# Attention probabilities laid by head pairs and transposed as whole squares, in a two-layer vision tower

## The chip, the cores and the metric

The kernel runs on one NeuronCore of a Trainium2 chip. The metric is device time in microseconds (us) of one execution. Five engines work side by side: PE (TensorE, matmuls; its weight loads are shown as PEld), DVE (VectorE), ACT (ScalarE), POOL (GpSimd) and SP (SyncE, which here issues DMAs). They meet at semaphores only.

## The reference

32 images of 112x112x3 become 49 tokens of width 192 each. Two layers follow. Cut to what the change touches:

```python
# layer 0, second half: mixture-of-heads attention, 12 heads of 64, gated per token and head
q, k = layernorm(q), layernorm(k)
attn = softmax(einsum('bhqd,bhkd->bhqk', q * 64**-0.5, k))
o = einsum('bhqk,bhkd->bhqd', attn, v)
masked_gates = concatenate([w0[..., 0:1] * shared_gates, w0[..., 1:2] * routed_gates], -1)  # [b, n, 12]
o = (masked_gates[..., None] * o).reshape(B, N, 768) @ proj_w + proj_b
# layer 1, first half: latent attention, 12 heads of 16; 17 context tokens see context only, 32 see all
attn_lat = softmax(einsum('bid,bkd->bik', q_lat, kv));  attn_ctx = softmax(einsum('bid,bkd->bik', q_ctx, kv_ctx))
out = concat(merge(attn_ctx @ lkv_ctx) @ Wo_ctx, merge(attn_lat @ lkv) @ Wo_lat)
```

Ahead of the first lies the patch embedding and a retention layer, behind the second a mixture of 16 experts with 2 per token. All is float32.

## The kernel before

A tile is two images, 98 tokens; a round works on two tiles (`hf` 0 and 1). There are 16 tiles and 8 rounds. A round is a software pipeline of three pairs of tiles: `b0, b1` (this pair: the heads attention of layer 0), `a0, a1` (the next pair: embedding and retention) and `c0, c1` (the pair before: latent attention and router of layer 1). Round 0 has no `c`, rounds 1 to 6 are one loop body, the last round is straight code with its own order. Then the expert part follows, some 190 us.

The order of each engine's work is written out by hand in four functions named `round_` and `last`, one pair per engine; nothing plans it. Each step waits on named semaphores and raises one when done.

An attention of one tile runs so (line numbers of the profile). `s` (heads) or `s1` (latent) makes 24 score products of 49x49 on PE, one per head and image (L699); image 0 lands in rows 0 to 48 of the PSUM buffer, image 1 in rows 64 to 112, a head in 49 columns. DVE takes each row's maximum (L1633) and adds its negative on the way into `pr` or `pr1` (L1638). ACT takes exp in place (L1162). In the heads attention DVE then sums the rows (L1659), inverts (L1663), multiplies by the gates (L1668) and weighs the probabilities (`weigh`, L1673). `turn_p` or `turn_p1` transposes on PE: 24 matmuls of 49x49 against the identity (L709), again by head and image. ACT copies the result from PSUM into `pT` or `pT1` (L1136). `pv` (L829) or `pv1` (L878) multiplies by the values, 24 products per tile. Both attentions' PSUM buffers are `PS[hf]` and `PS[2 + hf]`.

The gates of a pair come from `gate(i, 0)` to `gate(i, 7)` on DVE, small steps scattered through the round. The last (L1777) writes `gates`, one row per token of the pair's image, one column per head. Each `gate` step but the first waits for the step before it.

On PE the round's order around the change is: `s1(c0)`, `turn_qk1(c1)`, `k(b1)`, `s1(c1)`, `turn_p1(c0)`, `v(b0)`, `turn_p1(c1)`, `pv1(c0)`, `v(b1)`, `turn_om(c0)`, `pv1(c1)`; later, from `v0_(a0)` on, which waits for the router's `below_top(c0)` on DVE (semaphore `rlg`): `turn_p(b0)`, `s0(a1)`, `v0_(a1)`, `pv(b0)`, `turn_p(b1)`, `o0(a0)`, `ranks`, `o0(a1)`, `pv(b1)`, `proj(b0)`, `proj(b1)`. `below_top` stands on DVE behind `row_sums(b0)`, `gate(i, 7)`, `top(c0)`, `inverse(b0)`, `top(c1)`, `chosen(c0)`, `gated(b0)` and `chosen(c1)`.

Of the kernel before, what the change touches and what calls it, by code (L numbers as in the profile page):

```python
# [9 lines left out]
N_TOK = GRID * GRID  # L10
# [94 lines left out]
def vit_tower(nc, a, out):  # L105
# [3 lines left out]
    with ctx:  # L109
# [81 lines left out]
        pr1 = sb("pr1", [128, 2, 768])  # L191
        pT1 = sb("pT1", [128, 2, 2 * HEADS])
        ropa, ropb = pr1[0:G, :, 0:2 * D], pr1[0:G, :, 2 * D:4 * D]
# [12 lines left out]
        gden = sb("gden", [G, 2, 2])  # L206
        gates = sb("gates", [G, 2, H0])

        rmx = sb("rmx", [P, 2, 8])
# [372 lines left out]

        def at0(hd):

            return 6 * (hd % 2) + hd // 2

        def at1(hd):

            return 6 * (hd % 2) + 3 * (hd // 2 % 2) + hd // 4

# [83 lines left out]
        def _(pe):  # L674
# [18 lines left out]

            def score(ps, hf, q, k, r0, r1, c0, place, alone):

                for i in range(2):
                    t0 = c0 + 64 * i
                    c1 = place // 6 * BANK + place % 6 * N_TOK
                    mm = pe.matmul(ps[rows_of_image(i), c1:c1 + N_TOK], q[r0:r1, hf, t0:t0 + N_TOK], k[r0:r1, hf, t0:t0 + N_TOK],  # L699
                                   start=alone, stop=True, skip_group_check=True)  # L700
                return mm

            def turned_heads(ps, src, hf):

                for n in range(6):
                    for b in range(2):
                        for i in range(2):
# [98 lines left out]
            def s(hf, t1):  # L806
                pe.wait_ge(S["qT"], t1)
                wait_apart(pe, S["kT"], t1)
                for hd in range(H0):
                    r0 = HD0 * (hd % 2)  # L810
                    mm = score(PS[hf], hf, qT, kT, r0, r0 + HD0, hd // 2 * G, at0(hd), True)
                mm.then_inc(S["psum_s"], 1)

            def turn_p(hf, t1):
                wait_apart(pe, S["pn"], t1)
                turned_heads(PS[hf], pr, hf).then_inc(S["psum_pT"], 1)

            def turn_p1(hf, t1):
                wait_apart(pe, S["ex1"], t1)
                turned_heads(PS[2 + hf], pr1, hf).then_inc(S["psum_p1T"], 1)  # L820

            def pv(hf, t1):
                pe.wait_ge(S["v"], t1)
                wait_apart(pe, S["pT"], t1)
                for m in range(6):
                    for i in range(2):
                        for b in range(2):
                            hd, r = 2 * m + b, rows_of_image(i)
                            mm = pe.matmul(PS[hf][64 * b:64 * b + HD0, i * BANK + m * N_TOK:i * BANK + (m + 1) * N_TOK],  # L829
                                           v_img[r, hf, hd * HD0:(hd + 1) * HD0], pT[r, hf, at0(hd) * N_TOK:(at0(hd) + 1) * N_TOK],  # L830
                                           start=True, stop=True, skip_group_check=True)
                mm.then_inc(S["psum_pv"], 1)
# [18 lines left out]
            def s1(hf, t1):  # L851
# [9 lines left out]
                for g in range(2):  # L861
                    if g:
                        pe.wait_ge(S["psum_s1a"], t1)
                    for j in range(3):
                        for b in range(2):
                            hd = 4 * j + 2 * g + b
                            r0 = PAD1 * (hd % 4)
                            mm = score(ps, hf, qT1, kT1, r0, r0 + PAD1, j * G, at1(hd), False)
                    mm.then_inc(S["psum_s1b" if g else "psum_s1a"], 1)

            def pv1(hf, t1):
                pe.wait_ge(S["v1"], t1)
                wait_apart(pe, S["p1T"], t1)
                w = HD1 + 1
                for hd in range(H1):
                    for i in range(2):
                        r = rows_of_image(i)
                        mm = pe.matmul(PS[2 + hf][r, hd * w:(hd + 1) * w], pT1[r, hf, at1(hd) * N_TOK:(at1(hd) + 1) * N_TOK],  # L878
                                       v1_aug[r, hf, hd * w:(hd + 1) * w], start=True, stop=True, skip_group_check=True)
# [244 lines left out]
        def _(act):  # L1124
# [34 lines left out]
            def expo(buf, ready, done, hf, t1):  # L1159
                act.wait_ge(S[ready], t1)  # L1160
                x = buf[0:G, hf, 0:2 * HEADS]
# [368 lines left out]
        def _(dve):  # L1530
            dve.memset(xn[1][:, :, D - 1:D], 1.0)
            dve.memset(xnT[1][:, :, :], 0.0)
            dve.memset(xnT[2][:, :, :], 0.0).then_inc(s_center, 1)
            dve.wait_ge(s_center, 1)
# [100 lines left out]
            def shifted(ps, buf, nm_buf, nm, done, hf, t1):  # L1635
                dve.wait_ge(S[nm], t1)
                for b in range(2):
                    mm = dve.tensor_tensor(v3(buf[0:G, hf, b * HEADS:(b + 1) * HEADS], 6), per_head(ps)[:, b, :, :],  # L1638
                                           nm_buf[:, hf, 6 * b:6 * b + 6].unsqueeze(2).broadcast_to([G, 6, N_TOK]), ALU.add)
# [13 lines left out]

            def heads(hf):
                return v3(pr[0:G, hf, 0:2 * HEADS], H0)

            def row_sums(hf, t1):
                dve.wait_ge(S["ex"], t1)
                dve.tensor_reduce(fac[:, hf, :], heads(hf), AX.X, ALU.add).then_inc(S["fac"], 1)  # L1659

# [4 lines left out]
            def gated(i, hf, t1):  # L1665
                dve.wait_ge(S["gates"], i + 1)
                dve.wait_ge(S["fac"], 3 * t1 - 1)
                dve.tensor_tensor(v3(fac[:, hf, :], 2), v3(fac[:, hf, :], 2), gates[:, hf, :].rearrange("p (m b) -> p b m", b=2),  # L1668
                                  ALU.mult).then_inc(S["fac"], 1)

            def weigh(hf, t1):
                dve.wait_ge(S["fac"], 3 * t1)
                dve.tensor_tensor(heads(hf), heads(hf), fac[:, hf, :].unsqueeze(2).broadcast_to([G, H0, N_TOK]), ALU.mult)\  # L1673
                    .then_inc(S["pn"], 1)
# [64 lines left out]

            GS = 8  # L1740

            def gate(i, n):
# [519 lines left out]
```

## Time and profile before

| | |
|---|---|
| runs (median, lowest, highest) | 722.97, 722.94, 726.0 us |
| the profiled execution | 722.4 us, its span 720.7 us |
| mean granted clock of TensorE | 0.939 of 2.4 GHz |
| PE busy | 641.5 us (89% of the span), 8120 matmul records |
| PEld busy | 509.2 us (71%) |
| DVE, ACT, POOL busy | 418.3 us (58%), 329.3 us (46%), 296.8 us (41%) |
| L709, all turns | 1536 records, 43.1 us |
| L699, all scores | 3 forms: 768 records of 64 rows, 768 of 32 rows |
| a full round | 55.3 us (six of them) |

A float32 matmul shows as two records on PE, each with a weight load; a transpose (L684) shows as one. A row of the chain of waits gives the time for which a piece of work held up the end; overlapped time is not in it, so that many small matmuls show a shorter time there than on the engine's own timeline.

### The profile page before, as it was taken

How to read it: one execution, taken by the hardware profiler on the slowest of the kernel's cores; microseconds unless marked ns; L12 is line 12 of the kernel's file. 1: busy time of each engine (PE TensorE's matmuls, PEld its weight loads, DVE VectorE, ACT ScalarE, POOL GpSimd, SP SyncE). 2: the span in 40 equal slices, each digit the busy share in tenths (PEclk: the TensorE clock that was granted, in tenths of full speed). 3: DMA queues.
4: the chain of work that ended last, by engine and by line, in shares of the span. 5: the costliest groups of instructions: out<-in, count | busy, mean ns of one | idle time of the engine just before them, and what ended most of it. 6: DMA issues, size and time to landing. Idle time of an engine off the chain costs nothing.

```text
span 720.7 us, 21696 instructions
## 1 busy us (share of the span) xinstructions
PE 641.5 (89%) x8120; PEld 509.2 (71%) x8120; DVE 418.3 (58%) x1497; ACT 329.3 (46%) x653; POOL 296.8 (41%) x398
## 2 busy tenths in 40 slices
PE   7799999999999999999999987883499999999980
PEld 6658568578568568668668646672399999999970
DVE  3766577478578578578579577335244444444424
ACT  1154434435435344344344344121277777777740
POOL 2521641762661661671581480173233333333220
PEclk9899999999999999999999999655599999999995
DMA  8520010000001001001000289000345445421107
GB/s 309 151 71 16 2 27 12 17 10 23 17 0 33 17 0 33 17 0 33 17 0 0 66 242 325 11 11 17 108 128 173 142 167 172 147 96 40 40 25 202
DMA packets 28709, 52.58 MB, mean 73 GB/s; under 512 B 4427, under 2 KB 19631, under 8 KB 28290
## 3 DMA queue, kind: packets, MB, share of 16 engines
q1 hardware_dynamic: 21272, 40.00, 18.0%
q0 software_dynamic: 5408, 10.35, 4.5%
q10 hardware_dynamic: 1994, 1.76, 0.8%
q8 instruction: 22, 0.36, 0.2%
q14 instruction: 13, 0.11, 0.0%
HBM read 37.97 MB, written 14.13 MB: 72 GB/s over the span
## 4 chain that ended last, share of the span: by engine, by line
PE 70%; DVE 11%; issue 6%; POOL 5%; DMA 4%; ACT 1%; SPq 1%; POOLq 0%; DVEq 0%
PE slot L387 11%; PE slot L371 8%; PE slot L772 7%; PE slot L691 6%; PE slot L709 5%; PE slot L376 5%; PE slot L837 5%; PE slot L777 4%; PE slot L728 3%; PE slot L684 3%; PE slot L878 3%; POOL expert_rows L1431 3%; PE slot L699 2%; DMA b<-in_w_last 2%; PE slot L829 2%
## 5 line engine op out<-in xcount | busy, mean ns | idle before, releaser
L1353 POOL TENSOR_SCALAR mv<-mv 98x2 f32<-98x2 f32 x32 | 7.4, 231 | 218.8 <-DVE mv L1588 218.8
L464 POOL DMA_INDIRECT expert_parts<-ye,token x40 | 39.8, 996 | 121.0 <-DVE ye L552 114.1
L772 PE MATMUL slot<-ring,xnT 128*113 128x384 f32 x192 | 73.7, 506 | 2.6 <-ACT xnT L1136 1.6
L532 DVE COPY pT<-ring 128x1152 f32 x40 | 31.3, 782 | 65.2 <-PE slot L376 61.5
L371 PE MATMUL slot<-xeT,pT 128*128 128x128 f32 x480 | 63.4, 283 | 0.0
L371 PEld LDWEIGHTS slot<-xeT,pT 128*128 128x128 f32 x480 | 58.9, 195 | 2.4
L1136 ACT ACTIVATE xnT<-slot 96x196 f32<-96x196 f32 (+1 forms) x64 | 19.1, 329 | 76.0 <-PE slot L684 38.7
L772 PEld LDWEIGHTS slot<-ring,xnT 128*113 128x113 f32 x192 | 31.0, 178 | 24.2 <-issue 4.0
L709 PEld LDWEIGHTS slot<-ident,pr 49*49 49x49 f32 x1536 | 39.7, 127 | 8.5 <-issue 8.2
L709 PE MATMUL slot<-ident,pr 49*49 49x49 f32 x1536 | 43.1, 212 | 2.1 <-ACT pr L1162 1.3
L777 PE MATMUL slot<-ring,xnT 64*113 64x384 f32 x192 | 44.4, 537 | 0.0
L387 PE MATMUL slot<-pr 128*128 128x192 f32 x240 | 42.4, 327 | 0.0
L387 PE MATMUL slot<-qT,pr 128*128 128x192 f32 x240 | 42.3, 326 | 0.0
L546 DVE TENSOR_TENSOR yb<-slot,b 128x192 f32<-128x192 f32 x40 | 14.3, 358 | 46.4 <-PE slot L387 46.4
L1362 POOL TENSOR_TENSOR ss<-ss,neg_half 113x12 f32<-113x12 f32 x16 | 39.6, 2476 | 1.3
L1431 POOL DMA_INDIRECT expert_rows<-xrow,slot_u x32 | 31.9, 996 | 19.0 <-issue 19.0
L387 PEld LDWEIGHTS slot<-qT,pr 128*128 128x128 f32 x240 | 39.5, 190 | 0.0
L423 ACT ACTIVATE pr<-slot,pr 128x128 f32<-128x128 f32 x120 | 33.2, 376 | 12.4 <-PE slot L376 12.2
L387 PEld LDWEIGHTS slot<-pr 128*128 128x128 f32 x240 | 38.5, 190 | 0.1
L1595 DVE TENSOR_SCALAR xn<-h_all,mv,rstd 98x192 f32 (+3 forms) x64 | 26.3, 444 | 20.2 <-POOL rstd L1355 20.0
L376 PE MATMUL slot<-xeT,pT 64*128 64x128 f32 x480 | 37.9, 291 | 0.0
L1362 POOL TENSOR_TENSOR lr<-lr,neg_half 113x12 f32<-113x12 f32 x16 | 36.5, 2280 | 1.3
(204 smaller groups left out, 1522.1 us busy)
## 6 DMA issues: line engine op xcount, KB each, us to landing
ring<-in_w SPq DMA_DIRECT2D x16, 579.0 KB
ring<-in_w SPq DMA_DIRECT2D x16, 576.0 KB
expert_rows<-blank SPq DMA_DIRECT2D x16, 394.1 KB
x_in<-in_x SPq DMA_DIRECT2D x16, 294.0 KB, 2.9
xe<-expert_rows POOLq DMA_DIRECT2D x40, 97.0 KB, 3.1
ring<-expert_parts SPq DMA_DIRECT2D x8, 294.0 KB
ring<-in_w_moh SPq DMA_DIRECT2D x1, 1742.0 KB, 10.9
b<-in_b SPq DMA_DIRECT2D x1, 1536.0 KB, 6.1
```

The lines of the kernel that those rows point to most:

```text
L371: pe.matmul(ps[:, at(f):at(f) + ET], w[:, 128 * f:128 * f + 128], xeT[:, b, ET * odd:ET * odd + ET], start=f < 2, stop=False, skip_group_c ...
L376: mm = pe.matmul(ps[:, at(f):at(f) + ET], w[r0:r0 + LO, c0:c0 + 128], xeT[r0:r0 + LO, b, ET * (1 - odd):ET * (1 - odd) + ET], start=False, ...
L387: mm = pe.matmul(PS[b % 2][:, BANK:BANK + D], hT[:, b % 2, ET * f:ET * f + ET], w2[b % 2][:, f * D:f * D + D], start=f == 0, stop=f == FC - 1)
L423: m = act.activation(hT[:, n, ET * f:ET * f + ET], PS[2 + n][:, at(f):at(f) + ET], ACT.Gelu, bias=w2[n][:, FC * D + f:FC * D + f + 1])
L464: pool.indirect_dma_start(out=parts, out_offset=bass.IndirectOffsetOnAxis(ap=token[:, b, 0:1], axis=0), in_=ye[:, b, :], in_offset=None).t ...
L691: mm = pe.matmul(dst, lhsT[0:k, hf, c * step:c * step + cols], rhs(c, k), start=c == 0, stop=c == 1)
L709: mm = pe.matmul(ps[r, b * BANK + n * N_TOK:b * BANK + (n + 1) * N_TOK], src[r, hf, c0:c0 + N_TOK], ident[r, 64 * i:64 * i + N_TOK], start ...
L772: pe.matmul(PS[hf][0:G, b * BANK:b * BANK + n], xnT[1][:, hf, 128 * b:128 * b + G], w_moh[:, c0:c0 + n], start=True, stop=False, skip_grou ...
L777: mm = pe.matmul(PS[hf][0:G, b * BANK:b * BANK + n], xnT[1][r0:r0 + LO, hf, t0:t0 + G], w_moh[r0:r0 + LO, c0:c0 + n], start=False, stop=Tr ...
L837: mm = pe.matmul(PS[hf][0:P, 0:D], oT[:, hf, c * P:(c + 1) * P], w_proj[:, c, :], start=c == 0, stop=c == 5)
L1362: pool.tensor_tensor(v, v, neg_half[:, 0:12], ALU.pow).then_inc(S[done], 1)
L1431: pool.indirect_dma_start(out=rows_dram, out_offset=bass.IndirectOffsetOnAxis(ap=slot_u[:, k, hf:hf + 1], axis=0), in_=xrow[:, k, hf, :], ...
```

## The change

Three things change together, for both attentions.

The scores are laid by head pairs. Rows 0 to 48 of a score buffer now hold one head of a pair and rows 64 to 112 the other; in the columns, the two images of that pair stand side by side. In SBUF, `pr` and `pr1` have each 49 columns at a step of 64, so that one pair is a square of 113x113 with a gap in the middle of both sides. The 24 score products are the same, in another order and to other rows.

The square is transposed whole, by 6 transposes instead of 24 matmuls. Its rows are then image and key, its columns head and query, and `pv` and `pv1` find their operands there as before. `pT` and `pT1` are 678 columns wide instead of 588, and so is ACT's copy.

The gates are per token of an image in the rows; now the rows are heads of a pair. So the last gate step, after waiting for its own result, copies `gates` in four pieces of 49 rows into a new buffer `placed`, two of them from one half of the rows into the other. `gated` reads `placed`.

```diff
-            def turned_heads(ps, src, hf):
-                for n in range(6):
-                    for b in range(2):
-                        for i in range(2):
-                            c0, r = (6 * b + n) * N_TOK, rows_of_image(i)
-                            mm = pe.matmul(ps[r, b * BANK + n * N_TOK:b * BANK + (n + 1) * N_TOK], src[r, hf, c0:c0 + N_TOK],
-                                           ident[r, 64 * i:64 * i + N_TOK], start=True, stop=True, skip_group_check=True)
+            def turned_pairs(ps, src, hf):
+                for m in range(6):
+                    c0 = m // 3 * BANK + m % 3 * G
+                    mm = pe.transpose(ps[0:G, c0:c0 + G], src[0:G, hf, 128 * m:128 * m + G], ident[0:G, 0:G])
                 return mm
...
             def s(hf, t1):
-                for hd in range(H0):
-                    r0 = HD0 * (hd % 2)
-                    mm = score(PS[hf], hf, qT, kT, r0, r0 + HD0, hd // 2 * G, at0(hd), True)
+                for m in range(0, 6, 2):
+                    for i in range(2):
+                        for p in range(2):
+                            for b in range(2):
+                                r0, t0, c0 = HD0 * b, (m + p) * G + 64 * i, b * BANK + (m + i) * N_TOK
+                                mm = pe.matmul(PS[hf][rows_of_image(p), c0:c0 + N_TOK], qT[r0:r0 + HD0, hf, t0:t0 + N_TOK],
+                                               kT[r0:r0 + HD0, hf, t0:t0 + N_TOK], start=True, stop=True, skip_group_check=True)
...
             def s1(hf, t1):
...
-                    for j in range(3):
+                    for i, j in ((0, 0), (0, 1), (1, 0), (1, 1), (0, 2), (1, 2)):
                         for b in range(2):
                             hd = 4 * j + 2 * g + b
-                            r0 = PAD1 * (hd % 4)
-                            mm = score(ps, hf, qT1, kT1, r0, r0 + PAD1, j * G, at1(hd), False)
+                            r0, (m, p), t0 = PAD1 * (hd % 4), place1(hd), j * G + 64 * i
+                            c1 = b * BANK + (2 * (m % 3) + i) * N_TOK
+                            mm = pe.matmul(ps[rows_of_image(p), c1:c1 + N_TOK], qT1[r0:r0 + PAD1, hf, t0:t0 + N_TOK],
+                                           kT1[r0:r0 + PAD1, hf, t0:t0 + N_TOK], start=False, stop=True, skip_group_check=True)
...
             def p_t(buf, s, ready, done, hf, t1):
-                copy(v3(buf[0:G, hf, 0:2 * HEADS], 2), banks(PS[s + hf], G, HEADS), ready, done, t1)
+                copy(v3(buf[0:G, hf, 0:6 * G], 2), banks(PS[s + hf], G, 3 * G), ready, done, t1)
...
-                    m = dve.scalar_tensor_tensor(gates[:, :, SH:H0], gmask[:, :, :], 4.0,
-                                                 gden[:, :, 1:2].broadcast_to([G, 2, RH]), ALU.mult, ALU.mult)
-                m.then_inc(S["gates" if n == GS - 1 else "gstep"], 1)
+                    dve.scalar_tensor_tensor(gates[:, :, SH:H0], gmask[:, :, :], 4.0,
+                                             gden[:, :, 1:2].broadcast_to([G, 2, RH]), ALU.mult, ALU.mult).then_inc(S["gstep"], 1)
+                    dve.wait_ge(S["gstep"], (GS - 1) * (i + 1))
+                    for p in range(2):
+                        for z in range(2):
+                            src = gates[rows_of_image(z), :, :].rearrange("t a (m p b) -> t a b m p", m=3, p=2)[:, :, :, :, p]
+                            dst = placed[rows_of_image(p), :, :].rearrange("t a (b m z) -> t a b m z", b=2, m=3)[:, :, :, :, z]
+                            m = dve.tensor_copy(dst, src)
+                m.then_inc(S["gates" if n == GS - 2 else "gstep"], 1)
```

On PE in a full round, from the last scores of `c1` to `pv1(c0)`, the order before is (names without buffer numbers; `slot` is PSUM):

```order
L699 MATMUL slot<-kT,qT 49x49 x11
L709 MATMUL slot<-ident,pr 49x49 [waits ex1]
L709 MATMUL slot<-ident,pr 49x49 x23
L772 MATMUL slot<-ring,xnT 113x384 [waits ck]
L772 MATMUL slot<-ring,xnT 113x398
L777 MATMUL slot<-ring,xnT 113x384
L777 MATMUL slot<-ring,xnT 113x398
L709 MATMUL slot<-ident,pr 49x49 [waits ex1]
L709 MATMUL slot<-ident,pr 49x49 x23
L878 MATMUL slot<-v_aug,pT 49x17 [waits v1,p1T]
```

The same stretch of the changed kernel is:

```order
L863 MATMUL slot<-kT,qT 49x49 x11
L700 MATMUL slot<-ident,pr 113x113 [waits ex1]
L700 MATMUL slot<-ident,pr 113x113 x5
L762 MATMUL slot<-ring,xnT 113x384 [waits ck]
L762 MATMUL slot<-ring,xnT 113x398
L767 MATMUL slot<-ring,xnT 113x384
L767 MATMUL slot<-ring,xnT 113x398
L700 MATMUL slot<-ident,pr 113x113 [waits ex1]
L700 MATMUL slot<-ident,pr 113x113 x5
L875 MATMUL slot<-v_aug,pT 49x17 [waits v1,p1T]
```

Each turn goes from 24 matmuls to 6; nothing else moves, and the waits are the same.

On DVE in a full round, from the last gate step to the router's `below_top(c0)` (`lgm`), before:

```order
L1777 SCALAR_TENSOR_TENSOR gates<-gmask,gden 113x2x10 [waits gstep]
L1837 MAX rmx<-slot 98x8 [waits psum_rt]
L1662 ISA
L1663 RECIPROCAL fac<-fac 113x12 [waits fac]
L1837 MAX rmx<-slot 98x8 [waits psum_rt]
L1841 MAX_INDEX ridx<-rmx,slot 98x8 [waits rtop]
```

In the changed kernel:

```order
L1772 SCALAR_TENSOR_TENSOR gates<-gmask,gden 113x2x10 [waits gstep]
L1774 REGISTER_ALU
L1779 COPY placed<-gates 49x12 [waits gstep]
L1779 COPY placed<-gates 49x12 x3
L1838 MAX rmx<-slot 98x8 [waits psum_rt]
L1657 ISA
L1658 RECIPROCAL fac<-fac 113x12 [waits fac]
L1838 MAX rmx<-slot 98x8 [waits psum_rt]
```

Four copies, the first with a wait for the gate step just ahead, now stand in front of the router's maxima and of all that follows them.

## Rows read from the trace of the kernel before

**Rows 1.** Windows, stretches A to D: length, each engine's busy us, clock, DMA.
```profile
246.70:272.60 25.90, 25.24 (x384) 17.35 (x385) 18.33 (x65) 11.54 (x20) 18.09 (x23) 1.00 0.03 5
272.60:281.60 9.00, 8.55 (x168) 7.44 (x165) 8.49 (x36) 5.60 (x11) 2.97 (x7) 1.00 0.17 52
281.60:292.90 11.30, 11.30 (x238) 10.37 (x239) 7.15 (x34) 3.47 (x7) 0.95 (x2) 1.00 0.00 0
292.90:302.00 9.10, 8.37 (x33) 3.75 (x31) 5.01 (x17) 2.99 (x7) 5.87 (x8) 1.00 0.12 33
```

**Rows 2.** Chain of waits in A: start, us on the chain, engine and line.
```profile
247.54 1.29 PE slot L772 x4
...
250.77 0.73 PE slot L684 x6
...
254.73 1.23 PE slot L709 x48
255.97 1.50 PE slot L772 x4
...
259.56 1.07 PE slot L878 x48
...
263.32 1.21 PE slot L878 x48
```

**Rows 3.** Timeline of DVE in A: start, us, operation, [idle before it].
```profile
260.68 0.17 DVE L1819 TENSOR_SCALAR fac<-slot 113x12 f32<-113x12 f32 x1 [1.26 <-PE slot L878]
```

**Rows 4.** Chain of waits in C.
```profile
283.72 0.52 PE slot L758 x4
...
285.74 1.10 PE slot L709 x48
286.84 0.50 PE slot L765 x2
...
287.63 0.38 PE slot L765 x2
```

**Rows 5.** Timeline of PE at the end of B.
```profile
281.60 0.89 PE L691 MATMUL slot<-ring,xnT 97*98 97x192 f32 x4 [0.24 <-DVE lgm L1846]
```

**Rows 6.** Timeline of DVE: dependent steps, the last gate step, two free copies.
```profile
258.82 0.17 DVE L1609 TENSOR_SCALAR rs_bits<-ss 113x24 int32<-113x24 int32 x1
259.02 0.18 DVE L1612 TENSOR_SCALAR rs<-rs_bits 113x24 int32<-113x24 int32 x1
...
280.38 0.17 DVE L1777 SCALAR_TENSOR_TENSOR gates<-gmask,gden 113x20 f32<-113x20 f32 x1
280.47 0.17 DVE L1837 MAX8 rmx<-slot 98x8 f32<-98x16 f32 x1
...
293.36 0.16 DVE L1897 COPY xrow<-rsum 98x2 f32<-98x2 f32 x1
293.42 0.16 DVE L1898 TENSOR_TENSOR xrow<-lge,rsum 98x2 f32<-98x2 f32 x1
```

**Rows 7.** Chain of waits in A, first group of the latent scores.
```profile
249.91 0.33 PE slot L699 x23
```

**Rows 8.** Timeline of PE in the last round: a stall, and the last turns.
```profile
449.87 1.20 PE L829 MATMUL slot<-pT,v_img 49*64 49x49 f32 x34 [3.18 <-issue]
...
474.41 4.24 PE L709 MATMUL slot<-ident,pr 49*49 49x49 f32 x96 [1.26 <-ACT pr L1162]
```

**Rows 9.** Chain of waits: projections of a full round and of the last.
```profile
288.86 4.09 PE slot L837 x24
...
451.06 5.89 PE slot L837 x24
```

**Rows 10.** Timeline of POOL in the last round: the last value step of `b1`.
```profile
479.46 0.59 POOL L1408 TENSOR_TENSOR v_aug<-lc,ln_gb 113x192 f32<-113x192 f32 x1
```

**Rows 11.** Groups by line on ACT: busy us, mean ns | idle before.
```profile
L1154 ACT ACTIVATE ring<-slot 113x768 f32<-113x768 f32 x32 | 25.9, 810 | 0.0
L1136 ACT ACTIVATE pT<-slot 113x588 f32<-113x588 f32 x32 | 21.0, 657 | 32.3 <-PE slot L709 32.3
```

More of the change, by code:

```diff
@@ L191, in vit_tower @@
         pr1 = sb("pr1", [128, 2, 768])
-        pT1 = sb("pT1", [128, 2, 2 * HEADS])
+        pT1 = sb("pT1", [128, 2, 6 * G])
         ropa, ropb = pr1[0:G, :, 0:2 * D], pr1[0:G, :, 2 * D:4 * D]
@@ L207, in vit_tower @@
         gates = sb("gates", [G, 2, H0])
+        placed = sb("placed", [G, 2, H0])
         rmx = sb("rmx", [P, 2, 8])
@@ L580, in vit_tower, with place1, blocks @@
         block = ctx.enter_context(nc.Block())
[L583 to L589, printed above, removed]
+        def place1(hd):
+            n = 3 * (hd // 2 % 2) + hd // 4
+            return 3 * (hd % 2) + n // 2, n % 2
+        def blocks(buf, hf):
+            return buf[0:G, hf, 0:768].rearrange("p (n t) -> p n t", t=64)[:, :, 0:N_TOK]
         def rows_of_image(i):
@@ L692, in over_width @@
                 return mm
-            def score(ps, hf, q, k, r0, r1, c0, place, alone):
-                for i in range(2):
[L697 to L701, printed above, removed]
-            def turned_heads(ps, src, hf):
-                for n in range(6):
-                    for b in range(2):
-                        for i in range(2):
-                            c0, r = (6 * b + n) * N_TOK, rows_of_image(i)
-                            mm = pe.matmul(ps[r, b * BANK + n * N_TOK:b * BANK + (n + 1) * N_TOK], src[r, hf, c0:c0 + N_TOK],
-                                           ident[r, 64 * i:64 * i + N_TOK], start=True, stop=True, skip_group_check=True)
+            def turned_pairs(ps, src, hf):
+                for m in range(6):
+                    c0 = m // 3 * BANK + m % 3 * G
+                    mm = pe.transpose(ps[0:G, c0:c0 + G], src[0:G, hf, 128 * m:128 * m + G], ident[0:G, 0:G])
                 return mm
@@ L815, in turn_p @@
                 wait_apart(pe, S["pn"], t1)
-                turned_heads(PS[hf], pr, hf).then_inc(S["psum_pT"], 1)
+                turned_pairs(PS[hf], pr, hf).then_inc(S["psum_pT"], 1)
             def turn_p1(hf, t1):
                 wait_apart(pe, S["ex1"], t1)
-                turned_heads(PS[2 + hf], pr1, hf).then_inc(S["psum_p1T"], 1)
+                turned_pairs(PS[2 + hf], pr1, hf).then_inc(S["psum_p1T"], 1)
             def pv(hf, t1):
@@ L875, in pv1 @@
                 for hd in range(H1):
+                    m, p = place1(hd)
                     for i in range(2):
-                        r = rows_of_image(i)
-                        mm = pe.matmul(PS[2 + hf][r, hd * w:(hd + 1) * w], pT1[r, hf, at1(hd) * N_TOK:(at1(hd) + 1) * N_TOK],
+                        r, c0 = rows_of_image(i), m * G + 64 * p
+                        mm = pe.matmul(PS[2 + hf][r, hd * w:(hd + 1) * w], pT1[r, hf, c0:c0 + N_TOK],
                                        v1_aug[r, hf, hd * w:(hd + 1) * w], start=True, stop=True, skip_group_check=True)
@@ L1532, in _ @@
             dve.memset(xnT[1][:, :, :], 0.0)
+            dve.memset(placed[:, :, :], 0.0)
             dve.memset(xnT[2][:, :, :], 0.0).then_inc(s_center, 1)
@@ L1667, in gated @@
                 dve.wait_ge(S["fac"], 3 * t1 - 1)
-                dve.tensor_tensor(v3(fac[:, hf, :], 2), v3(fac[:, hf, :], 2), gates[:, hf, :].rearrange("p (m b) -> p b m", b=2),
+                dve.tensor_tensor(v3(fac[:, hf, :], 2), v3(fac[:, hf, :], 2), v3(placed[:, hf, :], 2),
                                   ALU.mult).then_inc(S["fac"], 1)
@@ L1672, in weigh @@
                 dve.wait_ge(S["fac"], 3 * t1)
-                dve.tensor_tensor(heads(hf), heads(hf), fac[:, hf, :].unsqueeze(2).broadcast_to([G, H0, N_TOK]), ALU.mult)\
+                dve.tensor_tensor(blocks(pr, hf), blocks(pr, hf), fac[:, hf, :].unsqueeze(2).broadcast_to([G, H0, N_TOK]), ALU.mult)\
                     .then_inc(S["pn"], 1)
@@ L1738, in pick @@
                                       ALU.subtract).then_inc(S["gsub"], 1)
-            GS = 8
+            GS = 9
             def gate(i, n):
```

12 lines of the change are left out of this document (5 added, 7 removed).

## Prediction, made before the changed kernel was run

> **What bounds the kernel now.** I read the granted clock and the engines' busy time by stage first, then the chain of waits through one full round, then the timelines of PE, DVE and POOL beside it. Six of the eight rounds are full and alike, 55.3 us each. I cut one into four stretches [rows 1]: A, from the first turn of the rotated q and k to the end of the patch embedding (25.9 us, PE busy 25.24); B, from there to the value product of the next pair (9.0 us, PE 8.55, DVE 8.49); C, to the end of the projections (11.3 us, PE 11.30); D, to the next round (9.1 us). PE is full in A and C, so what it saves there is saved. In B one DVE chain (embedding, statistics, maxima, shifts, row sums, router maxima, `below_top`) sets the end: PE reaches the value product and waits 0.24 us for it [rows 5]. D hangs on PE's last projection and then on statistics, POOL's scatter and POOL's `rotate`; no edit touches it. So A and C count by PE's time, B by DVE's.
>
> **The turns in A.** A turn of one tile is 24 fp32 matmuls in 48 records today, 1.23 us on the chain when PE comes from full-width work, and becomes 6 transposes of 113x113. The trace has such transposes: six of q and k take 0.73 us [rows 2], the change of tile layout behind the scores included. The old turn also leaves the array in 64-row tiles, and the product behind it pays for it: `v` starts with 1.50 us behind a turn, 1.29 behind transposes. The first turn saves 1.23 - 0.73 + 1.50 - 1.29 = 0.71. The second is followed by `pv1`, which now pays the change back itself (1.21 behind transposes, 1.07 behind a turn [rows 2]): 0.50 - 0.14 = 0.36. Together -1.07. What could be late next: `attended` on DVE waits 1.26 us for `pv1` today [rows 3], so DVE follows 1.07 earlier with 0.2 to spare.
>
> **The scores in A.** Their number and size stay, their order and target rows change. Today four tiles of the array are used in turn, at 0.33 us for 23 records, 14.3 ns each [rows 7]. In `s1` the last four matmuls of each group now all land on one half of the output rows, so only two tiles alternate. The nearest row for two alternating tiles is the old turn, 1.23/48 = 25.6 ns. Bounds: a gain of 0.1 us a call (row groups now alternate on every matmul), and all 48 records at 25.6 ns, +0.54 a call. I take the last eight records of each group at that pace: 2 x 8 x 11.3 ns = 0.18 a call, rounded to 0.15, twice a round: +0.3. For `s`, in B, PE has its wait as cover, and DVE reads the maxima only after its norms. A comes to -0.8.
>
> **The gates in B.** `gate` ends with a wait on DVE's own last result and four copies of 49 rows, ahead of the router maximum, so the whole chain behind them moves. Today the next operation starts 0.09 us after the last gate step. A step that waits for the one before it starts 0.20 later (two rows of `root_k`), two free copies 0.06 to 0.07 apart [rows 6]. No row shows a copy from one half of the rows to the other. Lower bound 0.20 + 4 x 0.07 = 0.48, upper bound 0.20 + 4 x 0.20 = 1.00; I take 0.7, near the middle, since no row is like such a copy. PE cannot hide it, since its wait in B is for DVE already: B +0.7.
> The Trainium skill speaks against these copies (VectorE: DVE Perf Modes, "Two Vector instructions with no wait between them"): an instruction whose operands start in another quadrant than those of the one before is held until every earlier one has finished. Copies of 0.16 us would then stand end to end, 0.20 + 4 x 0.16 = 0.84, and six rounds would cost 0.8 us more than I take. No run here shows such a pair yet.
>
> **The turns in C.** The first again saves 0.50; `s0` behind it, 0.52, loses its change of layout (I take 0.15 off). The second follows `pv`, already in tiles: 1.10 to 0.73, and the retention product behind it falls from 0.50 to the 0.38 of the one that follows full-width work [rows 4]: 0.37 + 0.12. That is -1.14. Two covers get thin. ScalarE copies 678 columns, not 588; by 657 ns for 588 columns and 810 for 768 [rows 11] that is +0.08 us per copy; and `weigh` of the second tile, on DVE, was hidden by the slower turn. I give 0.1 back for both: C -1.0. In A these copies have over 0.5 us of cover.
>
> **Without price.** Exp, row sums, `weigh` and the shifted scores handle as many elements as before, in 49-wide pieces that most of them had already. The new memset runs once, ahead of the loads.
>
> **First and last round.** The first has only C's two turns and DVE's copies; without router work between gate and `weigh` about half of the copies' price shows: -1.1 + 0.4 = -0.7. In the last, straight code runs while weights arrive. The first turns there wait for `weigh`, which the copies push back as much as the turns save. The last two turns (4.24 us [rows 8]) would end earlier, but `pv1` needs `v1_aug`, which POOL gives at 480.05 [rows 10], after their end at 478.65: nothing saved. One thing may change a lot: inside the last `pv` PE stands 3.18 us with no releaser [rows 8], and the projections behind it take 5.89 us where a full round has 4.09 [rows 9]: 4.98 us in all. PE waits for nothing of the program, and weights are loading, so I read it as its own instructions arriving late. Of the instructions ahead of that place in the last round four turns lose 42 of 48 matmul records each, so that it is another place of the program that comes up while weights load. The stall may vanish, move to the output projections, or stay. Bounds 0 and -5.0; I take -2.5, in the middle, since no row decides.
>
> **Sum.** A full round -0.8 + 0.7 - 1.0 = -1.1; six of them -6.6; first -0.7; last -2.5: -9.8 us. The profiled execution took 722.4 us (span 720.7 and 1.7 around it): 712.6. The median of the runs is 0.6 above it, so I predict 713.
>
> **Rivals.**
> The covers are gone: scores and copies both at their upper bounds (+1.1 in A, +1.0 in B), C at -0.8, the stall stays. A round then costs 0.0 + 1.0 - 0.8 = +0.2: 722.4 + 1.2 - 0.4, about 723, no change. For it speaks that DVE is 8.49 of 9.0 us busy in B; against it that both bounds come from slower work than this. 0.10.
> The clock falls: matmuls that keep TensorE at 2.4 GHz give way to transposes, and once a full round it drops to 1.2 GHz for a while. The projections in the last round show the price of one such fall, 5.89 - 4.09 = 1.8 us. Then 722.4 + 6 x (1.8 - 1.1) - 0.7 = 725.9 with the stall in place, still within half a per cent. Against it: B begins with 18 transposes of q and k, and its clock is 1.00 [rows 1]. The Trainium skill states the mechanism (TensorE: Matmul & The Clock Gate, "Part 4: PE-mode transpose": a transpose does not count as PE-busy in the same way); the trace gives it no support in B. 0.04.
> Slower: the scores' new order makes neighbours wait for each other, since every matmul now changes the row group. Place: `s1` in A. At twice the two-tile pace, 51 ns a record, a call costs 48 x 36.9 ns = 1.76 us more, 3.5 a round; less the 1.4 that the rest gives (1.1, and the 0.3 already counted), +2.1 a round, 12.6 in six: about 735. It decides from 14.3 + 1.4/96 = 29 ns a record. Against it: the old turn changes its row group on every matmul too and keeps 25.6. 0.06.
> The forecast, -4 to -17 us: 0.80.
>
> **Range and chances.** Best case: scores free (A -1.1), copies at 0.48, C -1.15: -1.8 a round, 10.6 in six, first -1.0, the stall gone, -5.0: 706 for the profile; a little more if the two tiles' copies overlap: 705. The other end is the first rival short of its worst: 721. What a measurement of this kernel can tell from no change is about 0.5%, 3.6 us. Faster by more: 0.81; within: 0.12; slower: 0.07.
>
> **What would show it.** PE: six records where 48 stood, near 0.7 us; `v` behind them near 1.29; `s1` within 0.2 us of 1.03. DVE: four copies between the gates and the router maximum, 0.5 to 1.0 us in all, and PE's wait in B near 0.9. Full rounds near 54.2 us. PE's clock at 1.00 in them. In the last round, the 3.18 us elsewhere, or gone. I am wrong if a full round is not shorter than 55 us, or if `pv` or the second turn in C starts to wait by more than 0.2 us.

## The result, and the profile after

| | before | changed |
|---|---|---|
| median of 20 runs, us | 726.49 (719.34 to 730.61) | 721.52 (713.06 to 729.44) |
| profiled execution, us (its span) | 722.4 (720.7) | 720.66 (719.0) |
| mean granted TensorE clock of that execution | 0.939 | 0.930 |

The ratio of the runs is 0.9928, with a 95% interval of 0.9899 to 0.9958: the change gains 0.7%, 5.0 us between the medians. The prediction was 713.0, with a range of 705 to 721, and a gain of 9.8 us. The sign was right, the size was twice what came, and the time lies half a us outside the range. (The kernel before, with 722.97 as the median of three runs, has 726.49 over twenty.) The medians here and below are of all executions, the ratios and their intervals leave out those more than 1.5% above the fastest of their kernel.

The full rounds did what was forecast. The windows of the changed kernel that answer to A, B, C and D in [rows 1]:

```profile
243.14:268.36 25.22, 24.62 (x300) 16.70 (x301) 18.61 (x65) 11.69 (x20) 18.08 (x23) 1.00 0.03 6
268.36:278.16 9.80, 8.55 (x168) 7.44 (x165) 9.20 (x40) 5.91 (x11) 2.96 (x7) 1.00 0.16 47
278.16:288.31 10.15, 10.14 (x154) 9.30 (x155) 7.06 (x34) 3.33 (x6) 0.95 (x2) 1.00 0.00 0
288.31:297.42 9.11, 8.38 (x33) 3.76 (x31) 5.01 (x17) 2.99 (x7) 5.87 (x8) 1.00 0.12 33
```

A is 0.68 us shorter (forecast 0.8), B 0.80 longer (0.7), C 1.15 shorter (1.0), D unchanged: -1.02 a round, where -1.1 stood in the sum. The chain of waits, start and us, for A and C against [rows 2, 4]:

```profile
250.45 0.39 PE slot L863 x21
250.88 0.57 PE slot L863 x24
251.45 0.78 PE slot L700 x6
252.23 1.32 PE slot L762 x4
...
254.40 0.78 PE slot L700 x6
255.18 1.21 PE slot L875 x48
...
279.05 0.70 PE slot L700 x6
279.75 0.35 PE slot L748 x4
...
281.61 0.82 PE slot L700 x6
282.42 0.33 PE slot L755 x2
```

A turn (L700) is six records and 0.70 to 0.82 us where 48 records took 1.10 to 1.23; `v` behind it starts with 1.32 instead of 1.50; `s0` and `o0` in C fall from 0.52 and 0.50 to 0.35 and 0.33. The scores `s1` (L863) rise from 0.33 [rows 7] and, for the second group, 0.49 to 0.39 and 0.57, by 0.14 a call. That second group in the chain before:

```profile
250.28 0.49 PE slot L699 x24
```

In B, DVE's timeline and, below it, PE's, against [rows 5, 6]:

```profile
276.13 0.17 DVE L1772 SCALAR_TENSOR_TENSOR gates<-gmask,gden 113x20 f32<-113x20 f32 x1
276.33 0.71 DVE L1779 COPY placed<-gates 49x12 f32<-49x12 f32 x4
277.08 0.18 DVE L1838 MAX8 rmx<-slot 98x8 f32<-98x16 f32 x1
...
278.16 0.90 PE L693 MATMUL slot<-ring,xnT 97*98 97x192 f32 x4 [1.04 <-DVE lgm L1847]
```

From the last gate step to the router's maximum there are 0.95 us, where 0.09 stood: the copies cost 0.86, and PE waits 1.04 for the end of that chain, where it waited 0.24.

So the last round starts 6.64 us earlier than before (its first transposes at 400.26, before at 406.90). Its output projections, though, end at 456.44, where they ended at 456.95. This stretch, in the same columns, before and after:

```profile
406.90:456.95 50.05, 42.90 (x710) 29.41 (x711) 30.79 (x99) 20.42 (x34) 24.38 (x30) 0.90 0.78 232
```
```profile
400.26:456.44 56.18, 43.42 (x542) 28.89 (x543) 31.94 (x103) 20.43 (x34) 23.68 (x30) 0.82 0.72 206
```

It is 6.13 us longer, with 168 PE records fewer. PE's timeline of the changed kernel there, against [rows 8, 9]. In brackets stands PE's idle time and what ended it; `issue` means that the profile shows nothing for which PE waited, and such idle time is called a stall here:

```profile
415.97 0.42 PE L863 MATMUL slot<-kT,qT 32*49 32x49 f32 x13 [0.16 <-issue]
...
430.38 0.75 PE L804 MATMUL slot<-kT,qT 64*49 64x49 f32 x24 [3.31 <-issue]
...
439.11 0.24 PE L804 MATMUL slot<-kT,qT 64*49 64x49 f32 x1 [3.49 <-issue]
...
440.40 2.85 PE L693 MATMUL slot<-w_out,omT 97*98 97x384 f32 x4 [0.51 <-ACT omT L1133]
...
452.62 3.82 PE L831 MATMUL slot<-w_proj,qT 128*98 128x192 f32 x22 [1.15 <-issue]
```

Two lines of the kernel before, for comparison, a shorter stall in the latent scores and a latent output product:

```profile
423.29 0.33 PE L699 MATMUL slot<-kT,qT 32*49 32x49 f32 x9 [0.89 <-issue]
...
439.08 1.50 PE L691 MATMUL slot<-w_out,omT 97*98 97x384 f32 x4 [0.51 <-ACT omT L1136]
```

The stall of 3.18 us in the last value product is gone, and three stand in its place, 7.95 us together: half way through the scores of `b0`, at the last record of the scores of `b1`, and behind the first matmul of the projections. And TensorE's clock was at its lower level, 0.50 or 1.2 GHz, from 427.5 to 448.0, where the kernel before has it for some 10 us of the stretch: the latent output products take 2.85 us each, before 1.50.

### The profile page after: what moved, and what is told of

It is laid out like the page before. It is cut to its first block, busy times and chain, and to the rows that moved or that the text cites. A ratio compares the mean times of both kernels' runs of the same rounds, so it can differ in the third digit from the quotient of the medians.

```text
span 719.0 us, 19047 instructions
## 1 busy us (share of the span) xinstructions
PE 630.0 (88%) x6776; PEld 496.4 (69%) x6776; DVE 426.1 (59%) x1530; ACT 331.1 (46%) x653; POOL 295.6 (41%) x398
## 3 DMA queue, kind: packets, MB, share of 16 engines
q10 hardware_dynamic: 1994, 1.76, 0.8%
## 4 chain that ended last, share of the span: by engine, by line
PE 67%; DVE 13%; issue 8%; POOL 5%; DMA 4%; ACT 1%; SPq 1%; POOLq 0%; DVEq 0%
PE slot L388 11%; PE slot L372 8%; PE slot L693 7%; PE slot L762 7%; PE slot L377 5%; PE slot L831 5%; PE slot L767 4%; PE slot L700 3%; PE slot L718 3%; PE slot L686 3%; PE slot L875 3%; POOL expert_rows L1428 3%; PE slot L863 2%; DMA b<-in_w_last 2%; PE slot L823 2%
## 5 line engine op out<-in xcount | busy, mean ns | idle before, releaser
L762 PE MATMUL slot<-ring,xnT 128*113 128x384 f32 x192 | 72.2, 498 | 2.6 <-ACT xnT L1133 1.6
L1631 DVE TENSOR_REDUCE nmax<-slot 113x12 f32<-113x588 f32 x32 | 24.5, 765 | 22.2 <-PE slot L863 14.5
L1359 POOL TENSOR_TENSOR ss<-ss,neg_half 113x12 f32<-113x12 f32 x16 | 36.8, 2298 | 1.3
L424 ACT ACTIVATE pr<-slot,qT 128x128 f32<-128x128 f32 x120 | 33.1, 375 | 7.7 <-PE slot L377 7.7
```

The costliest lines, as they stand in the source:

```text
L424: m = act.activation(hT[:, n, ET * f:ET * f + ET], PS[2 + n][:, at(f):at(f) + ET], ACT.Gelu, bias=w2[n][:, FC * D + f:FC * D + f + 1])
L762: pe.matmul(PS[hf][0:G, b * BANK:b * BANK + n], xnT[1][:, hf, 128 * b:128 * b + G], w_moh[:, c0:c0 + n], start=True, stop=False, skip_grou ...
L1359: pool.tensor_tensor(v, v, neg_half[:, 0:12], ALU.pow).then_inc(S[done], 1)
```

## The experiments

Each run below the first two rows stood beside runs of the kernel before on its own chip, whose medians were 724.8 to 725.4 us. The table gives the median, the ratio to the kernel before with its interval, and for the profiled execution the last round's stretch from its first transposes to the end of the last output projections: length, mean clock and longest stall. The last three columns are of one execution each; `after_cut_half`'s (710.89 us) was the fastest of six.

| kernel | median | ratio | stretch | clock | longest stall |
|---|---|---|---|---|---|
| before | 726.49 | | 50.05 | 0.90 | 3.18 |
| changed | 721.52 | 0.9928 [0.9899, 0.9958] | 56.18 | 0.82 | 3.49 |
| after_late_weights | 718.76 | 0.9925 [0.9897, 0.9953] | 51.68 | 0.83 | 2.49 |
| before_late_weights | 722.02 | 0.9928 [0.9881, 0.9974] | 51.68 | 0.77 | none over 0.3 |
| after_quiet | 724.24 | 1.0017 [0.9985, 1.0049] | 48.30 | 0.86 | 0.84 |
| before_quiet | 726.68 | 1.0016 [0.9985, 1.0047] | 46.96 | 0.89 | 0.48 |
| after_shifted_blocks | 732.41 (one run) | | 47.26 | 0.86 | none over 0.1 |
| after_cut_half | 714.86 | 0.9864 [0.9820, 0.9907] | 45.42 | 0.89 | 0.47 |
| before_cut_half | 736.06 | 1.0148 [1.0094, 1.0201] | 51.55 | 0.80 | 1.95 |
| after_late_and_filled | 716.42 | 0.9863 [0.9823, 0.9903] | 47.40 | 0.96 | 2.38 |
| best_first_half | 710.22 | 0.9796 [0.9754, 0.9839] | 43.43 | 1.00 | 0.28 |
| best_both_halves | 706.77 | 0.9752 [0.9711, 0.9794] | 43.73 | 1.00 | 0.28 |

### The transfers taken out of the last round

Two transfers run beside the last round: the pads (`expert_rows<-blank`) and the weights of the first experts. SyncE now waits for the last projections ahead of the weights (`late_weights`), or ahead of the pads and the weights (`quiet`):

```
+            sp.wait_ge(S["psum_proj"], TILES)
             weights(0)
```

after_late_weights, expected: 

> The changed kernel, with SyncE holding back the first four experts' weights (4.6 MB) until the last output projections are done. Theory (PE's program is fetched in blocks of 256 instructions, and in the straight code of the last round each block's fetch queues among the expert weights): the stalls of 3.49 us (end of the scores of b1) and 1.15 us (second matmul of the output projections) fall under 0.5 us each; the one of 3.31 us (half way through the scores of b0, while the 16 pads are still being written) may stay. The last round gets 4 to 7 us shorter, the median 4 to 7 us lower than the changed kernel's 721.5: 714.5 to 717.5. Rival (the stalls are PE's own, or a data wait that the records hide): the stalls stay within 0.5 us, and the median within 2 us of 721.5.

before_late_weights, expected: 

> The kernel before, with the same hold on the weights. Theory: the 3.18 us stall in the last value product is gone and the projections behind it take 4.1 to 4.9 us where they took 5.9; the median 3 to 5 us below the kernel before. Rival (stall not from the weights): no change, within 1.5 us.

PE's timeline of after_late_weights, two stalls and the product between them:

```profile
429.39 0.75 PE L805 MATMUL slot<-kT,qT 64*49 64x49 f32 x24 [2.49 <-issue]
...
435.69 2.85 PE L694 MATMUL slot<-w_out,omT 97*98 97x384 f32 x4 [0.51 <-ACT omT L1134]
...
447.94 3.82 PE L832 MATMUL slot<-w_proj,qT 128*98 128x192 f32 x22 [0.95 <-issue]
```

The 3.49 us stall went with the weights, and so did the 3.18 us stall of the kernel before. The stall while pads are written stayed, as the theory allowed. But at the projections 0.95 of 1.15 us stayed, with no transfer under way. And after_late_weights, against its own base, is no faster than the changed kernel (0.9925 and 0.9928): in the profiled executions the projections end 4.7 us earlier, the kernel 2.0. In before_late_weights, which gains 0.7%, the stretch did not get shorter at all, and the windows say why:

```profile
427.50:451.50 24.00, 22.98 (x388) 18.12 (x385) 15.01 (x55) 7.62 (x13) 4.28 (x8) 0.51 0.38 101
```

Its clock is at half for these 24 us, against 10 in the kernel before: no stall, but a stretch 1.6 us longer. So the clock is a second cause.

after_quiet, expected: 

> The changed kernel, with the 16 pads (6.3 MB) and then the weights held back until the last output projections are done, so that the first 50 us of the last round have no such traffic. Theory: no stall without releaser above 0.3 us up to the projections; the part of the last round up to their end takes 42 to 46 us (56 in the changed kernel's profile, 49.7 in the profile before); median 709 to 714. The pads now run beside the second half (about 450 to 477 us), where a block boundary in the latent scores or the last latent value product may stall by 1 to 3 us. The spread over executions, 16 us for the changed kernel, falls under 5 us. Rival: stalls stay, spread stays, 719 to 723.

before_quiet, expected: 

> The kernel before with the same hold on pads and weights. Theory: its stalls of 0.89 and 3.18 us vanish; median 716 to 721. Against the changed kernel with the same hold the difference shows what the change gives without the stalls: 6 full rounds of 1.0 us, 0.5 in the first, 0 to 2 in the last, 6.5 to 8.5 us in all. If the rounds' gain were lost elsewhere than in the stalls, the difference would stay near 5 us or less.

Both lost their large stalls (0.84 and 0.48 us are the longest left), and the stretch was 48.30 and 46.96 us. In these two the change gains nothing in the stretch: its clock was at half for 13.7 us there, against 10.2. But the medians lie 10 and 6 us above what was expected, 2.4 us apart where 6.5 to 8.5 stood, and the executions of after_quiet still spread over 7 us. Its chain:

```profile
474.21 9.12 DMA expert_rows<-blank
...
484.55 1.07 POOL expert_rows L1430
```

The pads now end at 483.33, and the scatter waits for them. What was won up to the projections was lost behind them, where the transfer now stands on another chain.

### The cuts between the blocks moved

after_shifted_blocks adds waits that are met already (`pe.wait_ge(s_ident, 16)`, 256 written, 128 in the program) ahead of PE's first work; the other two add this in the start-up, ahead of the retention's output products:

```
+                    for _ in range(32 if fn is o0 else 0):
+                        pe.matmul(PS[0][0:32, 0:32], ident[0:32, 0:32], ident[0:32, 0:32], start=True, stop=True, skip_group_check=True)
```

after_shifted_blocks, expected: 

> The changed kernel with 128 more instructions on PE at the program's start (waits that are met already), so that the same code of the last round is cut into blocks of 256 instructions half a block earlier. Theory (fetch by blocks): while pads and weights load, the stalls without releaser leave their places (24th record of the scores of b0, last record of the scores of b1, 2nd record of the output projections) and can stand only at the new cuts: 24th record of the latent scores of c0, 16th of the latent value product of c0, 33rd of that of c1, 36th of the value product of b0. At least two of these stall by over 0.5 us. Rival (a wait in the data or in PE itself at those operations): stalls stay where they were. The time itself may go either way by some us.

after_cut_half, expected: 

> The changed kernel with 32 matmuls of 32x32 without use (128 instructions) on PE in the start-up, where PE waits 3.5 us for DVE, so that they cost nothing. They move the cuts between PE's blocks of 256 instructions half a block, as the 128 waits did; pads and weights load as before. Theory (what is lost in the last round hangs on where the cuts fall): no stall of over 1 us up to the last projections, and these end 6 to 9 us earlier after the round's start than in the changed kernel (47 to 50 us where it took 55.8); median 712 to 716. Rival (the run with the waits was lucky, or its later start spared it the stalls): stalls at the new cuts of together 4 to 8 us, median 718 to 723.

before_cut_half, expected: 

> The kernel before with the same 32 small matmuls in its start-up. Theory: its 3.18 us stall (14th record of the last value product) is no cut any more and goes; the new cuts lie half a block away, so other stalls of 0 to 4 us may come. Time within 5 us of the kernel before on either side. If the 32 matmuls helped for another cause (the clock, the start), it would gain as much as the changed kernel does with them, 6 to 9 us.

In the first, with pads and weights as they were, the stretch has no stall at all: neither at the old places, against the rival, nor at the new ones, against the theory's second half. The 128 waits cost 14 us at the program's start, so that its time says nothing. after_cut_half shows the same without that price:

```profile
399.76:445.18 45.42, 41.19 (x542) 27.92 (x543) 31.77 (x103) 20.60 (x34) 23.71 (x30) 0.89 0.86 254
```

10.8 us shorter than in the changed kernel with the same work, at a higher DMA rate (254 GB/s against 206), and a median of 714.86, within what was expected. By the ratios the gain on the changed kernel is 0.6%, and this profiled execution was the fastest of six, so that the typical gain is nearer 5 to 7 us than 10.8. That the lost time hangs on where the cuts fall is shown. Here each packet started 2 to 6 us after PE had entered the block before it; in the changed kernel 6 to 12. What sets that delay stays open: in after_quiet, with nothing else on the queues, it was 0.7 to 9.1 us, and in after_late_weights 11.0 us ahead of the projections, where no transfer was under way.

The kernel before, with the same 32 matmuls, got 11 us slower, far outside the 5 expected. The line of its page on the instruction queue, and the chain at one place in a full round:

```profile
q8 instruction: 68, 1.11, 0.7%
```
```profile
242.24 0.34 ACT xnT L1138
242.58 1.87 issue
244.45 1.59 PE slot L772 x2
```

68 packets where the kernel before has 22, and 39 of them between 140 and 400 us, where that has none: the loop's body is fetched again in every round, which then takes 56.8 to 58.5 us instead of 55.31. The body has 1664 instructions. As it stood it touched 7 blocks, and half a block on it touches 8. The changed kernel's has 1328, 6 blocks either way, and after_cut_half fetches none of it again.

### The clock

after_late_and_filled: weights held back, and 13 matmuls without use where PE waits:

```
+            def fill(slot, n):
+                for _ in range(n):
+                    pe.matmul(PS[slot][:, 0:112], ident[:, :], ident[:, 0:112], start=True, stop=True, skip_group_check=True)
...
+                fill(0, 4)
                 turn_q(*b0)
...
+                fill(2, 3)
                 turn_p1(*c0)
...
+                fill(0, 6)
                 turn_k(*b0)
```

Expected: 

> The changed kernel with the weights held back as before, and 13 matmuls of 128x112 without use (some 0.19 us each) in places where PE waits in the last round: 4 ahead of the turn of q of b0, 3 ahead of the first latent turn, 6 ahead of the turn of k of b0. With the weights alone held back the granted clock was 0.50 from 427.3 to 444.4 us. Theory (the clock fell because PE was less busy between 416 and 428, where the turns are shorter than they were and PE waits for ScalarE's copies): the clock stays at 1.00 or falls at least 8 us later; the two latent output products take 1.5 us each where they took 2.85; the projections end 4 to 6 us earlier than the 451.7 of the kernel with the weights held back alone; median 712 to 716. The fillers add 52 instructions, so the block cuts move, and one stall of up to 2.5 us may still stand while pads load. Rival (the clock falls because of the DMA's load or of something else, not PE's idle time): it falls at about the same place, projections end no earlier than 450, median 718 to 722.

```profile
421.51 0.42 PE L869 MATMUL slot<-kT,qT 32*49 32x49 f32 x13 [2.38 <-issue]
...
438.17 1.50 PE L694 MATMUL slot<-w_out,omT 97*98 97x384 f32 x4 [0.51 <-ACT omT L1142]
...
440.38 1.50 PE L694 MATMUL slot<-w_out,omT 97*98 97x384 f32 x4 [0.51 <-ACT omT L1142]
```

Behind the stall of 2.38 us the clock was at half for 3.4 us and then at 1.00 to 453; the latent output products take 1.50 us again. The stretch is 4.3 us shorter than with the weights alone held back. The transfers were the same, so filling PE's idle time is what kept the clock up; the fillers also move the cuts by 52 instructions, and the stalls with them. The two versions below, with the same fillers and no such stall, stay at 1.00 through the whole stretch, where each of the eleven kernels without fillers was at half for 10 us or more. The median, 716.42, is 0.4 above the range expected; a stall of 2.38 us at a cut is still in it.

### The copies of the gates

after_own_half_copies leaves out the moves between the two halves of the rows. Expected: 

> The changed kernel, but the four copies of the gates go from each half of the rows to the same half (the heads then get the wrong gates; number and size of the copies stay), in an order in which the half changes once instead of three times. From the last gate step to the router's first maximum the changed kernel takes 0.95 us. Theory (a DVE instruction on other rows than the one before is held until that has ended; free copies start 0.06 to 0.07 apart): 0.95 falls to 0.6 to 0.7. Rival (each copy of this kind takes its 0.17 to 0.19 us anyway): 0.9 to 1.0.

```profile
274.94 0.17 DVE L1772 SCALAR_TENSOR_TENSOR gates<-gmask,gden 113x20 f32<-113x20 f32 x1
275.14 0.51 DVE L1779 COPY placed<-gates 49x12 f32<-49x12 f32 x4
275.68 0.18 DVE L1838 MAX8 rmx<-slot 98x8 f32<-98x16 f32 x1
```

0.74 us, not 0.95, and full rounds of 54.08 instead of 54.28. The starts in the trace: two copies on the same half follow each other by 0.085 us, one on the other half by 0.17; in the changed kernel, where each copy reads another half than the one before, all four stand 0.18 apart, each behind the end of the one before. The mechanism is the one expected; the 0.74 us lie a little above the range. The rule of the Trainium skill that the prediction weighed (VectorE: DVE Perf Modes, "Two Vector instructions with no wait between them") agrees, and so does the 0.84 us that came from it, against 0.86.

after_copies_on_act: `act.activation(placed..., gates..., ACT.Copy)`, four times, behind the second exponential, in place of DVE's copies. Expected: 

> The changed kernel with the four copies of the gates on ScalarE (behind the second tile's exponential, where it waits) instead of on DVE. Theory (the copies lengthen DVE's chain in B by 0.80 us a full round, and PE waits for it): B falls from 9.74 to 9.0 to 9.3 us, as the four copies take some 0.9 us on ScalarE and the row factors may wait 0.2 to 0.3 for them; full rounds 53.6 to 53.9 us where they were 54.28; six rounds 2.4 to 4 us, median 717.5 to 719.5. Rival (the copies are hidden, B is longer for another cause): rounds stay within 0.15 of 54.28, median within 1.5 us of 721.5.

```profile
279.57 0.17 DVE L1674 TENSOR_TENSOR fac<-fac,placed 113x12 f32<-113x12 f32 x1 [0.70 <-ACT placed L1252]
```

Rounds of 54.32, median 722.69, ratio 0.9947 [0.9917, 0.9977]: nothing gained. The copies stand 0.24 us apart there, and the product with them stands ahead of the router's last steps on DVE, so that their wait took the place of their work: the theory of the price holds, that of the gain fell.

### A version that beats both

Five edits together: the cuts half a block on, the weights held back, the fillers, the copies on ScalarE, and on DVE the product with the gates moved behind the router's step:

```
-                gated(i, *b0)
                 if C:
                     chosen(*c1)
                     below_top(*c0)
+                gated(i, *b0)
                 weigh(*b0)
```

best_first_half, expected: 

> The changed kernel with four edits: the cuts half a block on (32 small matmuls), the weights held back until the last projections, the 13 filling matmuls in the last round, and the gates' copies on ScalarE with DVE's product with them moved behind the router's last step of the first tile, so that the router no longer waits for the copies. Full rounds 53.5 to 54.0 us (54.28), from B alone; the clock at 1.00 up to the last projections but for at most 4 us; median 704 to 711. If the copies on ScalarE still hold DVE up, rounds stay at 54.3 and the median lies 3 us higher.

best_both_halves (more fillers up to the last ranks), expected: 

> The same with 47 more filling matmuls in the second half of the last round, where the clock was 0.50 in nearly all runs. Theory (the half clock there costs time on the path: the last latent value product took 4.19 us, the last output products 5.3): the clock stays at 1.00 for most of it, these take 2.4 and 3.0 us, and the median is 3 to 7 us below that of the first version. Rival (the second half hangs on DVE, POOL and the scatter, PE's clock does not count): within 1.5 us of it. Since 188 instructions are added there, a cut may stall by 1 to 3 us.

Rounds take 53.95, where the copies on ScalarE alone left 54.32, and the clock stays at 1.00 up to the last projections; the medians are 14.6 and 18.0 us under the kernel before's on that chip, 2.0 and 2.5%. In the second the last latent value product (4.19 us in the changed kernel) is

```profile
465.07 2.49 PE L888 MATMUL slot<-v_aug,pT 49*49 49x17 f32 x96 [0.78 <-issue]
```

and the median 3.5 us lower than in the first: PE's clock counts in the second half too. What each of the other edits gives in these two was not separated.

## Why the prediction was wrong

Step by step, against the sum of -9.8 us (the profiled executions):

- **A**, -0.8: -0.68. The turns gave 0.94 of 1.07, as `v` and `pv1` behind them kept a little; `s1` cost 0.28, where +0.3 stood.
- **B**, +0.7: +0.80. The value between the bounds was too low by 0.1; copies that stand end to end, at 0.84, would have been nearer.
- **C**, -1.0: -1.15, without any of the waits for which 0.1 was given back.
- **Six full rounds**, -6.6: -6.1. **First round**, -0.7: about -0.5. The last round started 6.6 us earlier, where 7.3 stood.
- **Last round**, -2.5, bounds 0 and -5.0: here the prediction failed. It was +6.1 up to the projections' end, and -1.2 behind it: +4.9, outside both bounds. That compares one execution of each, and the one before was 4.1 us under its median, the changed one 0.9. By the medians' gain of 5.0 us, with the other parts as they are, some +1.6 is left for the last round (an estimate): still outside.

The reading of the 3.18 us as PE's instructions arriving late was right, and that another place of the program would come up there. The sizing was wrong: "may vanish, move to the output projections, or stay" takes it for one stall that can at most stay as it is. But the shorter turns renumber all that follows them, so every later cut falls elsewhere, and each cut can stall. The bound upwards had to be open: five cuts of the kernel before are crossed while pads and weights load, and two of them stalled, by 0.89 and 3.18 us. With the cuts moved again, one execution of the same kernel does the stretch in 45.42 us, 4.63 less than before: near the end of -5.0. Which of the two came was set by a count of instructions, and no row of the prediction could tell it: there the middle of the bounds was a guess.

The second part that the prediction lacked is the clock in the last round. The rival "the clock falls" looked at the full rounds, where it stayed at 1.00 as forecast. In the last round the clock was at half for 20.5 us of the stretch, against some 10. The fillers show that PE's idle time there counts for it. That the shorter turns bring it about (0.8 us where 1.3 stood, between waits for ScalarE's copies that do not get shorter) is not shown. The kernel before has the long turns in all its variants and was at half for 10, 24, 10 and 20 us (as it is, late weights, quiet, cut moved), the changed kernel for 20.5, 17, 14 and 10. Over whole executions it does run with a lower clock: 0.9285 in the mean of twelve of after_quiet, 0.9353 in twelve of before_quiet. And the time goes with it: of the twenty executions of the changed kernel the one of 713.06 us had 0.938, the one of 729.44 us 0.920.

The other rivals: the covers did not go, and the scores' new order costs 0.14 a call, not 1.76. Of the chances, "faster by over 0.5%" (0.81) came. The predicted time is missed by 8.5 us: 5.0 of them are gain that did not come, some 0.7 in the first and the full rounds and the rest in the last, and 3.5 that the kernel before has a median of 726.49 over twenty runs, where the three that the sum started from had 722.97.

## What to carry to other kernels

Before a change that alters the number of instructions, number them and look where the cuts fall in straight code that runs beside heavy transfers; in these last rounds every stall of over 0.3 us inside a run of equal matmuls stood at such a cut. Here 128 harmless instructions in an idle place were worth 5 to 7 us to one kernel and cost the other 11, as its loop's body then touched one block more. A stall that goes may come back as a slower clock (24 us at half, where 10 stood): read the granted clock of the stretch beside the stalls. Work moved off a busy engine gains only if its reader moves too.

## What the runs showed of the hardware

- PE's program comes in packets of 16 KB. A loop over 7 blocks was fetched once (no packet between 140 and 400 us); over 8 it was fetched in every round (39 packets there), for 1.5 to 3.2 us a round.
- At the stalls of the changed kernel PE went on 1.3 to 1.6 us after a packet's end. In its variants packets started 0.3 to 12 us after PE had entered the block before; 11.0 us were seen with no other transfer under way (after_late_weights), 2 to 6 with pads and weights loading (after_cut_half).
- DVE copies of 49x12 on the same rows start 0.085 us apart, on the other half of the rows 0.17 to 0.18. Four such copies stood 0.24 us apart on ScalarE.
- 128 waits that were met already cost PE 14 us at the program's start, some 110 ns each.
